# Causal attention on one core: q, k and the maximum stacked into one contraction, future keys cleared in the exponentials by GpSimd

## The chip, the cores and the metric

One core of one Trainium2 chip runs the whole program. The metric is the device time of one execution in microseconds (us), the median of several. Lower is better.

## The reference

Four blocks follow one another on x of 32 batches, 256 rows and 256 features: an attention over a context with 16 query heads and one shared key head, a feed-forward block with quantised activations, a second attention of the first kind, and a last block of causal attention with 16 heads of 16 features and then a mixture of four experts. The change lies in the causal attention, which computes, cut to what matters:

```
h = x_hat * n1_w                     # rms-normed rows of a layer-normed x
q, k, v = h @ wq.T, h @ wk.T, h @ wv.T      # 16 heads of 16
q, k = rms(q) * qn_w, rms(k) * kn_w         # per head
s = q @ k.T / 4,  -inf where key > query
o = softmax(s) @ v
x1 = x_hat + concat(o) @ wo.T        # its first 64 features get nothing added
```

## The kernel before, in words

`load_phase`, `mqa("A")`, `bit_ffn`, `mqa("C")`, `mha` and `experts` run one after the other. Each writes one instruction stream per engine by hand; semaphores tie the streams together. `mha` (L1019) is the causal attention. It takes one batch per step: 256 rows, so two tiles of 128 queries, two of 128 keys, 16 heads.

**Precision.** Products are made of numbers rounded to a short format (`F32R`) at one pass each. q and k are split on GpSimd into a high and a low part (`split`, L1243: cast and subtract into `QS` and `KS`), and a score is the sum of high x high, high x low and low x high (`PARTS`), three products with a contraction of 16 features.

**Two sets of scores.** `scores` (L1580) makes scores with queries on the partitions; `row_max` (L1447) on VectorE takes their negative maximum. `scores_t` (L1604) makes them again with keys on the partitions, adds the negative maximum, and `exps` (L1345) on ScalarE takes exponentials into `EX`, from which `values` (L1634) makes the output, with the sum of a row in a column of ones. Future keys are masked in both by a product of the identity with a mask matrix of -1e30 (`MASKQ` L1588, `MASKK` L1612), which also opens the accumulation.

**Slots.** There are 16 slots `s0` to `s15` of scores and 16 slots `t0` to `t15` of transposed scores a batch. A slot holds two heads and, by turns, one key tile or both: 256 or 512 columns. A group `x0` to `x7` on TensorE (`both`, L1623) makes two s slots and two t slots, in four row groups of the array of 32 rows each; two heads share 32 rows, so one of them must be zeroed: GpSimd writes `QE` and `KE`, copies of q and k times a mask of the even or odd head (`queries` L1224, `keys` L1234). The maxima are split in three 2-byte parts, transposed, evicted to `NMT` and added by a product with a selector `SEL` (L1619). PSUM has three banks for s, three for t and two work banks for everything else.

**The order.** Three strings set it. `MHA_PE` is TensorE's order of items in a step, `MHA_ACT` ScalarE's and `MHA_DVE` VectorE's. Step i makes the t slots of batch i, the s slots of batch i + 1, the projections of later ones (p0: transposed rows, p1 and p2: q and k, p3: v, p4 and p5: transposes of the normed q and k; R0 and R1 on VectorE and R on ScalarE: their root mean squares) and what is left of batch i - 1 (names with a minus: v1-, T0-, T1-, OT-, PR-). NM0 and NM1- carry the maxima's first and second half of heads. SP's queue only stores two results a batch (L1183, L1185).

**The first attention.** `mqa` already works as the causal attention will after the change: `split` there is followed by a store of q to memory (L432, L433), loads that stack it (`stack`, L443), and scores from one product with a contraction of 48 rows (L914), transposed scores from one of 50 rows (L932), the maximum among them.

Of the kernel before, what the change touches and what calls it, by code (L numbers as in the profile page):

```python
# [4 lines left out]
F32 = mybir.dt.float32  # L5
# [6 lines left out]
P = 128  # L12
# [41 lines left out]
MHA_PE = "x0 NM1- T0- x1 v1- x2 p3 T1- x3 p0 x4 p4 x5 p5 OT- x6 p1 NM0 x7 p2 v0 PR-"  # L54
MHA_ACT = "t0 t1 NM1- t2 t3 v1- R t4 t5 p3 t6 t7 p0 t8 t9 p4 t10 t11 p5 OT- t12 t13 p1 NM0 t14 t15 p2 v0"
MHA_DVE = "s0 s1 R0 s2 s3 T0- s4 s5 R1 s6 s7 T1- NM0 s8 s9 N s10 s11 PX- s12 s13 s14 s15 NM1 PR-"


class Kernel:
# [7 lines left out]
    def build(self):  # L67
        nc = self.nc
        with ExitStack() as c:
# [11 lines left out]
            self.PAIR = sb("pair_mask", [P, 2])  # L81
            self.SEL = sb("max_row_select", [P, P], BF16)
            self.STACK = sb("stack_marks", [P, 4])
            self.q_rows = [nc.dram_tensor(f"q_high_low{n}", (P, 3, 2, S), F32, kind="Internal").ap() for n in range(2)]
            self.nm_rows = [nc.dram_tensor(f"neg_max_rows{m}", (16, S), F32, kind="Internal").ap() for m in range(2)]
# [15 lines left out]
    def load_phase(self):  # L101
        nc, a = self.nc, self.a
        with ExitStack() as c:
# [5 lines left out]
            MARK = c.enter_context(nc.sbuf_tensor("select_column", [P, 1], F32))  # L109
# [32 lines left out]
            def _(dve):  # L142
# [8 lines left out]
                rows = self.IDF[:].rearrange("p (r c) -> p r c", r=4)  # L151
                for e in range(2):
                    nc.vector.tensor_reduce(self.PAIR[:, e:e + 1], rows[:, :, e * DK:(e + 1) * DK], AX.XY, ALU.add).then_inc(marks, 1)
                nc.vector.tensor_reduce(MARK[:], rows[:, :, 0:3], AX.XY, ALU.add).then_inc(marks, 1)
# [864 lines left out]
    def mha(self):  # L1019
        nc, a = self.nc, self.a  # L1020
        norm_on_vector, norm_on_scalar = self.norm_params(LN_EPS, EPS_RMS)
        with ExitStack() as c:
# [52 lines left out]
            w_bank_b = [self.PS[:, 6 + k, :].bitcast(BF16) for k in range(2)]  # L1075
# [5 lines left out]
            sq_step, ms_ready, ln_ready, rt_ready = sem("sq_step"), sem("ms_ready"), sem("ln_ready"), sem("rt_ready")  # L1081
            newton, qk_normed = sem("newton"), sem("qk_normed")
            split_step, ke_ready, qt_ready, vp_ready = sem("high_low"), sem("k_by_parity"), sem("q_by_parity"), sem("v_ones")
# [3 lines left out]
            xr_ready, x1_out = sem("xr_ready"), sem("x1_out")  # L1087
            y_ready, y_out = sem("y_ready"), sem("y_out")
# [6 lines left out]
            def there(i, x):  # L1095
# [6 lines left out]
                if x[0] == "t" or x == "v0":  # L1102
                    return 0 <= i < B
# [63 lines left out]
            N_CONST = 8  # L1167
# [3 lines left out]
            def _(sp):  # L1171
# [8 lines left out]
                def store(s):  # L1180
# [3 lines left out]
                    sp.wait_ge(y_ready, b + 1)  # L1184
                    sp.dma_start(self.out_rows[:, sl(2 * b, 2), :], YB[:]).then_inc(y_out, 16)  # L1185

                def step(s):
                    i = s[0]
                    if there(i, "PR-"):
                        store(s)  # L1190

                def tail(s):
                    store(s)
                    sp.wait_ge(y_out, 16 * B)
                    sp.wait_ge(x1_out, 16 * B)
# [1422 lines left out]
```

## Time and profile before

| | |
|---|---|
| median of 3 runs | 3971.84 us (3965.39 to 3976.39) |
| the profiled execution | 3985.52 us |
| its span, first to last instruction | 3983.7 us |
| TensorE (PE) busy | 3640.3 us, 91% |
| VectorE (DVE) busy | 2326.5 us, 58% |
| ScalarE (ACT) busy | 1911.8 us, 48% |
| GpSimd (POOL) busy | 942.2 us, 24% |
| the mean granted clock of TensorE | 0.955 of full |

Busy shares are averages over stages with different limits. The first attention lies at some 44 to 675 us, the feed-forward block at 710 to 1100, the second attention to 1843, the causal attention from there to 2721 and the experts after it. What a change in one stage is worth is read in that stage: from its windows, the time of one repetition, and the waits that end last.

### The profile page before, as it was taken

Reading aid. Unit: us, or ns where it says so; the run is one execution under the profiler, and the core shown is the slowest. Engines: PE = TensorE matmul, PEld = TensorE weight load, DVE = VectorE, ACT = ScalarE, POOL = GpSimd, SP = SyncE. Lnnn points to the kernel's source line nnn. Section 1 sums busy time; section 2 is a strip of 40 time slices with the busy share of each in tenths; the row PEclk is TensorE's granted clock in tenths of the full one; section 3 lists DMA queues with packets and bytes.
Section 4 is the critical chain, followed back from the end, with each engine's and each line's share of the span. In section 5 each row is a group of like instructions: output and inputs, shape, how many; then the busy total and the mean of one; then the engine's idle time right before and its main releaser. Section 6 shows DMA issues by size and latency. Waiting matters only on the chain. (4 is left out here: it accounts for less than half of the span.)

```text
span 3983.7 us, 78917 instructions
## 1 busy us (share of the span) xinstructions
PE 3640.3 (91%) x24682; PEld 2626.5 (66%) x24682; DVE 2326.5 (58%) x5371; ACT 1911.8 (48%) x3548; POOL 942.2 (24%) x2422
## 2 busy tenths in 40 slices
PE   4999997566679999996999999998999999999999
PEld 3666663344456666663566666666888888888888
DVE  5777775899847777774566666655333333333333
ACT  2666664788625555553455555553222222322222
POOL 2434341000023233232555555551000000000000
PEclk8999997788879999998899999998999999999999
DMA  5333331000022222220000000002010010001000
GB/s 160 103 102 106 104 105 54 1 0 0 3 77 91 88 89 92 86 89 15 12 21 19 18 21 21 21 22 98 17 32 16 16 32 17 16 17 33 16 17 16
DMA packets 160528, 185.56 MB, mean 47 GB/s; under 512 B 17936, under 2 KB 140816, under 8 KB 160400
## 3 DMA queue, kind: packets, MB, share of 16 engines
q1 hardware_dynamic: 160400, 183.82, 14.3%
q8 instruction: 85, 1.39, 0.1%
q14 instruction: 43, 0.35, 0.0%
HBM read 106.16 MB, written 77.59 MB: 46 GB/s over the span
## 5 line engine op out<-in xcount | busy, mean ns | idle before, releaser
L766 DVE TENSOR_REDUCE a_neg_max<-psum 128x2 f32<-128x512 f32 x512 | 328.2, 686 | 115.6 <-PE psum L914 111.0
L1453 DVE TENSOR_REDUCE d_neg_max<-psum 128x2 f32<-128x256 f32 (+1 forms) x512 | 261.3, 553 | 202.5 <-PE psum L1592 200.4
L766 DVE TENSOR_REDUCE c_neg_max<-psum 128x2 f32<-128x512 f32 x512 | 333.0, 685 | 67.3 <-PE psum L914 66.2
L665 ACT ACTIVATE c_exps<-psum 128x512 f32<-128x512 f32 x512 | 282.2, 596 | 101.0 <-PE psum L932 101.0
L1354 ACT ACTIVATE d_exps<-psum 128x512 f32<-128x512 f32 (+1 forms) x512 | 223.3, 488 | 221.7 <-PE psum L1619 220.2
L2544 PE MATMUL psum<-e_hidden_l,e_e_l_high 128*128 128x512 f32 x1024 | 321.1, 395 | 0.0
L665 ACT ACTIVATE a_exps<-psum 128x512 f32<-128x512 f32 x512 | 278.3, 595 | 6.9 <-PE psum L932 6.8
L2485 DVE SCALAR_TENSOR_TENSOR e_y<-psum,wts,e_y 128x192 f32<-128x192 f32 x256 | 107.0, 418 | 246.6 <-PE psum L2563 246.6
L2544 PEld LDWEIGHTS psum<-e_hidden_l,e_e_l_high 128*128 128x128 f32 x1024 | 192.8, 188 | 45.3
L2450 DVE CAST e_hidden_l<-e_hidden_f 128x512 fp32r<-128x512 f32 x160 | 70.9, 443 | 251.4 <-ACT e_hidden_f L2348 251.3
L1592 PE MATMUL psum<-d_k_by_parity,d_q_high_low 32*128 32x256 f32 (+1 forms) x1536 | 207.8, 374 | 0.0
L2348 ACT ACTIVATE e_hidden_f<-psum 128x512 f32<-128x512 f32 x160 | 94.6, 598 | 230.5 <-PE psum L2544 229.5
L1616 PE MATMUL psum<-d_q_by_parity,d_k_stationary 32*128 32x512 f32 (+1 forms) x1536 | 205.0, 370 | 0.0
L2544 PE MATMUL psum<-e_hidden_l,e_e_l_low 128*128 128x512 f32 x512 | 202.0, 395 | 0.0
L527 POOL TENSOR_TENSOR c_pool_dump<-c_pool_hold 128x1 f32<-128x1 f32 x288 | 57.2, 198 | 501.6 <-PE psum L957 209.0
L2563 PE MATMUL psum<-e_out_weights,e_hidden_e_up 128*128 128x192 f32 x1024 | 169.1, 326 | 0.0
L2563 PEld LDWEIGHTS psum<-e_out_weights,e_hidden_e_up 128*128 128x128 f32 x1024 | 166.1, 190 | 0.0
L2544 PE MATMUL psum<-e_xt,e_e_w_high 128*128 128x512 f32 x512 | 160.5, 395 | 0.0
L932 PE MATMUL psum<-c_q_stacked,c_k_stationary 50*128 50x512 f32 x512 | 142.7, 492 | 8.8 <-ACT c_exps L665 8.7
L1616 PEld LDWEIGHTS psum<-d_q_by_parity,d_k_stationary 32*128 32x128 f32 x1536 | 116.9, 184 | 47.7 <-issue 37.3
L1221 POOL TENSOR_TENSOR d_pool_dump<-d_pool_hold 128x1 f32<-128x1 f32 x320 | 62.1, 194 | 361.8 <-PE psum L1619 141.3
L2426 DVE TENSOR_REDUCE e_m<-e_logits 128x4 f32<-128x16 f32 x16 | 2.7, 170 | 242.8 <-ACT e_logits L2337 242.8
(382 smaller groups left out, 8977.5 us busy)
## 6 DMA issues: line engine op xcount, KB each, us to landing
a_q_stacked<-q_high_low SPq DMA_DIRECT2D x256, 96.0 KB, 2.2
c_q_stacked<-q_high_low SPq DMA_DIRECT2D x256, 96.0 KB, 2.2
q_high_low<-a_q_high_low SPq DMA_DIRECT2D x32, 512.0 KB, 2.7
q_high_low<-c_q_high_low SPq DMA_DIRECT2D x32, 512.0 KB, 2.7
x_all<-in_x_dram SPq DMA_DIRECT2D x4, 2048.0 KB, 15.9
a_ctx<-in_ctx_t_dram SPq DMA_DIRECT2D x32, 256.0 KB, 2.9
q_high_low<-a_q_high_low SPq DMA_DIRECT2D x32, 256.0 KB, 2.9
c_ctx<-in_ctx_t_dram SPq DMA_DIRECT2D x32, 256.0 KB, 2.8
```

Source lines behind the costliest of these rows:

```text
L665: s_.activation(EX[:, exp_slot(t)], st_bank[bank(n, t)], ACT.Exp).then_inc(exp_done, 1)
L766: v.tensor_reduce(NM[:, m, :, e, h], sc_bank[bank(n, u)].rearrange("p (t k) -> p t k", t=2), AX.X, ALU.max, negate=True).then_inc(sc_used, 1)
L932: mm(st_bank[bank(n, u)], KB[rows, n, c * P:(c + 1) * P], QST[rows, n, first:first + 2].rearrange("p h q -> p (h q)"), start=True, stop=Tr ...
L1354: s_.activation(EX[:, 4 * m + r, cols], st_bank[bank(n, t)][:, 0:256 if k else 512], ACT.Exp).then_inc(exp_done, 1)
L1453: v.tensor_reduce(NM[:, :, t, r, m], sc_bank[bank(n, u)][:, 0:512 if t else 256].rearrange("p (e k) -> p e k", e=2), AX.X, ALU.max, negate ...
L1592: i = mm(out, QS[rows, n, x, m, t * P:(t + 1) * P], KE[rows, y, m, :, 0:keys], start=False, stop=k == 2, skip_group_check=True)
L1616: mm(out, KT[rows, x, m, c * P:(c + 1) * P], QE[rows, y, m, :, first:S], start=False, stop=False, skip_group_check=True)
L2348: s_.activation(TMP[:, TMP_SLOT[n][k]], ring[at % RING], ACT.Gelu).then_inc(blk_used, 1)
L2450: v.tensor_copy(SPLIT[name][:, 0, b], TMP[:, slot]).then_inc(half_split, 1)
L2485: v.scalar_tensor_tensor(Y[:, t, M0:D], ob[m % 2], self.WTS[:, sl(4 * g + t, 1), e], Y[:, t, M0:D], ALU.mult, ALU.add).then_inc(o_used, 1)
L2544: i = mm(ring[at % RING], WT[name][x][:, cc, b * P:(b + 1) * P], rhs, start=cc == 0 and k == 0, stop=cc == chunks[name] - 1 and k == 2)
L2563: i = mm(ob[m % 2], PLAIN[src][:, cc, t * P:(t + 1) * P], WO[name][:, cc], start=cc == 0, stop=cc == 3)
```

## The change

One product per score replaces three. For it, q and k of a head lie stacked on 48 partitions: feature by feature, three rows each, q as (high, low, high) and k as (high, high, low). Two more rows of the stacked q, 48 and 49, hold the high and low part of the negative maximum, against two rows of ones in the stacked k. Two heads stand at partitions 0 and 64, so two products run at once instead of four.

[...] SP gets an order of its own, `MHA_SP`, with q3- and load1- for what is loaded a step later.

A slot is now one head with 384 columns: one key tile against all queries that may see it, the other against the late ones. Scores (s) still have the mask product. Transposed scores have none: GpSimd clears the exponentials of future keys after ScalarE has written them (`future`, eight a batch, items m0 to m7 in `MHA_POOL`), and `values` waits for that (`ex_masked`) in place of `exp_done`. `row_max` takes three maxima a slot and a minimum over two of them every eight slots. The t slots move two groups later: t12 to t15 are made in x0 and x1 of the next step.

```diff
-MHA_PE = "x0 NM1- T0- x1 v1- x2 p3 T1- x3 p0 x4 p4 x5 p5 OT- x6 p1 NM0 x7 p2 v0 PR-"
-MHA_ACT = "t0 t1 NM1- t2 t3 v1- R t4 t5 p3 t6 t7 p0 t8 t9 p4 t10 t11 p5 OT- t12 t13 p1 NM0 t14 t15 p2 v0"
-MHA_DVE = "s0 s1 R0 s2 s3 T0- s4 s5 R1 s6 s7 T1- NM0 s8 s9 N s10 s11 PX- s12 s13 s14 s15 NM1 PR-"
+MHA_PE = "T0- NM1- x0 x1 p3 v1- x2 p4 p5 x3 p0 x4 T1- x5 p1 x6 OT- x7 NM0 p2 PR- v0"
+MHA_ACT = "NM1- t12- t13- t14- t15- R v1- p3 t0 t1 p4 p5 t2 t3 p0 t4 t5 t6 t7 t8 p1 OT- t9 NM0 p2 t10 t11 v0"
+MHA_DVE = "T0- s0 R0 s1 R1 s2 s3 s4 s5 s6 s7 s8 s9 s10 s11 PX- T1- s12 s13 s14 s15 PR- N"
+MHA_POOL = "m6- m7- ones m0 split neg_max0 m1 m2 m3 neg_max1 m4 m5"
+MHA_SP = "NM1- q3- load1- store q0 NM0 q1 load0 q2 PR-"
...
+                def store(s, done):
+                    b, _, n = s
+                    sp.wait_ge(split_step, 4 * b + 4)
+                    sp.dma_start(self.k_rows[n][:, 0], KS[:, n, 0].bitcast(F32)).then_inc(rows_out, 16)
+                    sp.dma_start(self.k_rows[n][:, 1:3], KS[:, n].bitcast(F32)).then_inc(rows_out, 16)
+                    sp.dma_start(self.q_rows[n][:, 0:2], QS[:, n].bitcast(F32)).then_inc(rows_out, 16)
+                    sp.dma_start(self.q_rows[n][:, 2], QS[:, n, 0].bitcast(F32)).then_inc(rows_out, 16)
+                    sp.wait_ge(rows_out, done)
+
+                def stack(s, quarter):
+                    b, j, n = s
+                    m, pair = quarter // 2, quarter % 2
+                    if known(b, 2):
+                        sp.wait_ge(st_ready, 4 * (8 * (j - 1) + (4 * n + quarter + 1)))
+                    first = 4 * m + 2 * pair
+                    for stacked, source in ((QST, self.q_rows[n]), (KST, self.k_rows[n])):
+                        heads = source.rearrange("(e h d) k m s -> e m (d k) h s", e=2, h=4)
+                        for e in range(2):
+                            sp.dma_start(stacked[64 * e:64 * e + 3 * DK, n, first:first + 2].bitcast(F32),
+                                         heads[e, m, :, 2 * pair:2 * pair + 2]).then_inc(qk_in[m], 16)
...
+                def future(s, k):
+                    b, _, n = s
+                    m, h = k // 4, k % 4
+                    pool.wait_ge(exp_done, 16 * b + 2 * k + 2)
+                    hold(8 + 8 * n + k)
+                    pair = EX[:, 8 * m + h:8 * m + h + 5:4, 0:2 * P].rearrange("p e (c q) -> p e c q", c=2)
+                    g.affine_select(out=pair, in_=pair, compare_op=ALU.is_ge, fill=0.0, base=0,
+                                    pattern=[[0, 2], [0, 2], [1, P]], channel_multiplier=-1).then_inc(ex_masked, 1)
...
                 def scores(s, u):
...
-                        pe.wait_ge(ke_ready, 4 * b + 2 * m + 2)
+                        pe.wait_ge(qk_in[m], 128 * b + 128)
...
-                    rows = slice(32 * r, 32 * r + 32)
-                    for k, (x, y) in enumerate(PARTS):
-                        i = mm(out, QS[rows, n, x, m, t * P:(t + 1) * P], KE[rows, y, m, :, 0:keys],
-                               start=False, stop=k == 2, skip_group_check=True)
+                    rows = slice(64 * e, 64 * e + 3 * DK)
+                    mm(out[:, 0:S], QST[rows, n, 4 * m + h, P:S], KST[rows, n, 4 * m + h], start=False, stop=True, skip_group_check=True)
+                    yield
+                    mm(out[:, S:S + P], QST[rows, n, 4 * m + h, 0:P], KST[rows, n, 4 * m + h, 0:P],
+                       start=False, stop=True, skip_group_check=True).then_inc(sc_ready, 1)
...
                 def values(s, x):
...
-                    pe.wait_ge(exp_done, 16 * b + 8 * half + 8)
+                    pe.wait_ge(ex_masked, 8 * b + 4 * half + 4)
```

The constant memsets ahead of the stage change too: four of 32 partitions by 2048 elements for the rows of ones come in, those of `NMS` and `MASKK` go. The load phase drops the marks for the parity mask and the selector.

TensorE inside the loop, the group x1, first before and then in the change. L1616 and L1592 are the narrow products of t and s before; they go on alternating, twelve in all, and two of the selector (L1619) follow. In the change L1646 and L1648 are the products of s, L1662 and L1664 those of t:

```order
L1612 MATMUL psum<-d_mask_k,ident_b 128x2x128
L1588 MATMUL psum<-d_mask_q,ident_b 128x256
L1609 REGISTER_ALU
L1612 MATMUL psum<-d_mask_k,ident_b 128x2x128
L1585 REGISTER_ALU
L1588 MATMUL psum<-d_mask_q,ident_b 128x256
L1616 MATMUL psum<-d_q_by_parity,d_k_stationary 128x512
L1592 MATMUL psum<-d_k_by_parity,d_q_high_low 128x256
```

```order
L1642 MATMUL psum<-d_mask_q,ident_b 128x256
L1640 REGISTER_ALU
L1642 MATMUL psum<-d_mask_q,ident_b 128x256
L1646 MATMUL psum<-d_k_stacked,d_q_stacked 128x256 x2
L1648 MATMUL psum<-d_k_stacked,d_q_stacked 128x128 x2
L1659 REGISTER_ALU
L1662 MATMUL psum<-d_q_stacked,d_k_stacked 128x256
L1659 REGISTER_ALU
L1662 MATMUL psum<-d_q_stacked,d_k_stacked 128x256
L1664 MATMUL psum<-d_q_stacked,d_k_stacked 128x128 x2
```

Fourteen narrow products in four row groups have become eight in two, and the masks of the t slots are gone.

SP's queue inside the loop, in the change; before it held only the two stores of results. L1184 to L1187 are the item store, L1188 the wait for its landing, L1199 the loads q0 and then q1, with the maxima's store NM0 (L1205) between them:

```order
L1184 DMA k_high_low<-d_k_high_low 128x512
L1185 DMA k_high_low<-d_k_high_low 128x1024
L1186 DMA q_high_low<-d_q_high_low 128x1024
L1187 DMA q_high_low<-d_q_high_low 128x512
L1188 ISA
L1194 ISA
L1199 DMA d_q_stacked<-q_high_low 48x2x256 x2
L1199 DMA d_k_stacked<-k_high_low 48x2x256 x2
L1140 REGISTER_ALU
L1205 DMA neg_max_rows<-d_neg_max_t 16x256
L1194 ISA
L1199 DMA d_q_stacked<-q_high_low 48x2x256 x2
L1199 DMA d_k_stacked<-k_high_low 48x2x256 x2
```

Both quarters of loads that the next step's first scores need stand behind the store and its landing, and q1 behind the maxima's store as well.

GpSimd inside the loop, the start of a step: before, and then in the change from the clearing m7- to the split (L1299):

```order
L1221 TENSOR_TENSOR d_pool_dump<-d_pool_hold 128x1
L1230 TENSOR_SCALAR d_q_by_parity<-d_q_high_low,pair_mask 128x2x256 x2
L1231 COPY d_k_stationary<-d_k_high_low 128x2x256
L1235 ISA
L1237 ISA
L1221 TENSOR_TENSOR d_pool_dump<-d_pool_hold 128x1
L1240 TENSOR_SCALAR d_k_by_parity<-d_k_high_low,pair_mask 128x2x256 x2
```

```order
L1333 AFFINE_SELECT d_exps<-d_exps 128x2x256
L1140 ISA
L1135 ISA
L1288 TENSOR_TENSOR d_pool_dump<-d_pool_hold 128x1
L1309 COPY d_v_ones<-d_v_staged 128x32x16
L1330 ISA
L1288 TENSOR_TENSOR d_pool_dump<-d_pool_hold 128x1
L1333 AFFINE_SELECT d_exps<-d_exps 128x2x256
L1140 REGISTER_ALU
L1296 ISA
L1288 TENSOR_TENSOR d_pool_dump<-d_pool_hold 128x1
L1299 CAST d_k_high_low<-d_qk_t 128x512
```

The parity products and copies are gone, and clearings with a holding step each stand ahead of the ones and of the split.

## Rows read from the trace of the kernel before

**Rows 1.** Windows of 100 us: first attention, then the causal one; columns in the first row.
```profile
core 0: us, PE busy (x) PEld busy (x) DVE busy (x) ACT busy (x) POOL busy (x), PEclk, DMA share, GB/s
100.00:200.00 100.00, 97.55 (x703) 62.55 (x702) 75.49 (x154) 64.82 (x135) 39.94 (x113) 1.00 0.31 101
2100.00:2200.00 100.00, 99.98 (x1036) 63.98 (x1028) 61.82 (x141) 56.14 (x122) 56.37 (x125) 1.00 0.06 21
```
**Rows 2.** Timeline, VectorE: the step L1484, 19 batches apart (start, us, engine).
```profile
2111.44 0.55 DVE L1484 TENSOR_TENSOR d_x<-d_x,psum 128x384 f32<-128x384 f32 x1 [3.56 <-PE psum L1679]
...
2598.80 0.55 DVE L1484 TENSOR_TENSOR d_x<-d_x,psum 128x384 f32<-128x384 f32 x1 [3.57 <-PE psum L1679]
```
**Rows 3.** Timeline, TensorE, causal attention: parts of two groups of scores.
```profile
2402.71 0.27 PE L1612 MATMUL psum<-d_mask_k,ident_b 128*128 128x256 bf16 x1
...
2403.04 0.27 PE L1588 MATMUL psum<-d_mask_q,ident_b 128*128 128x256 bf16 x1
2403.24 0.38 PE L1616 MATMUL psum<-d_q_by_parity,d_k_stationary 32*128 32x256 f32 x1
...
2404.14 0.66 PE L1547 MATMUL psum<-ident_f,d_xn 128*128 128x128 f32 x4
2404.64 0.27 PE L1612 MATMUL psum<-d_mask_k,ident_b 128*128 128x256 bf16 x1
...
2406.37 0.63 PE L1547 MATMUL psum<-ident_f,d_qk 128*128 128x128 f32 x4
```
**Rows 4.** Timeline, TensorE, first attention: one group.
```profile
302.56 0.50 PE L932 MATMUL psum<-a_q_stacked,a_k_stationary 50*128 50x512 f32 x2
302.89 0.41 PE L914 MATMUL psum<-a_k_moving,a_q_stacked 48*128 48x256 f32 x4
303.23 0.66 PE L849 MATMUL psum<-ident_f,a_o 128*128 128x128 f32 x4
```
**Rows 5.** Groups by line, VectorE, whole span: busy us, mean ns, idle before.
```profile
L1453 DVE TENSOR_REDUCE d_neg_max<-psum 128x2 f32<-128x256 f32 (+1 forms) x512 | 261.3, 553 | 202.5 <-PE psum L1592 200.4
...
L1445 DVE TENSOR_TENSOR d_qk<-d_qk,d_qk_newton 128x1024 f32<-128x1024 f32 x32 | 39.6, 1238 | 1.1
L1429 DVE TENSOR_REDUCE d_qk_ms<-d_qk_sq 128x64 f32<-128x1024 f32 x32 | 38.6, 1206 | 14.3 <-ACT d_qk L1328 14.3
...
L1442 DVE TENSOR_TENSOR d_qk_newton<-d_qk_newton,d_qk_root 128x64 f32<-128x64 f32 x32 | 7.5, 234 | 1.1
```
**Rows 6.** Groups by line, ScalarE, whole span.
```profile
L1336 ACT ACTIVATE d_qk_t<-psum,d_part_w 128x512 f32<-128x512 f32 x64 | 44.1, 691 | 4.7 <-PE psum L1547 4.7
```
**Rows 7.** Groups by line and form, GpSimd, whole span.
```profile
L1221 POOL TENSOR_TENSOR d_pool_dump<-d_pool_hold 128x1 f32<-128x1 f32 x320 | 62.1, 194 | 361.8 <-PE psum L1619 141.3 <-ACT d_qk_t L1336 99.2 <-PE psum L1646 85.3
...
L1253 POOL TENSOR_TENSOR d_q_high_low<-d_qk_t,d_q_high_low 128x512 fp32r<-128x512 f32 x32 | 40.8, 1276 | 2.6
...
L1251 POOL CAST d_q_high_low<-d_qk_t 128x512 fp32r<-128x512 f32 x32 | 19.5, 609 | 0.0
...
L1215 POOL TENSOR_SCALAR_AFFINE_SELECT d_mask_q<-d_mask_q 128x128 bf16<-128x128 bf16 x1 | 0.3, 292 | 0.1
```
**Rows 8.** Timeline, SP's queue, first attention: store and first loads.
```profile
317.75 0.34 SPq L432 DMA_DIRECT2D q_high_low<-a_q_high_low  x1
...
321.15 0.81 SPq L443 DMA_DIRECT2D a_q_stacked<-q_high_low  x2
323.52 0.31 SPq L449 DMA_DIRECT2D neg_max_rows<-a_neg_max_t  x1
```
**Rows 9.** Windows of 0.5 us inside that store: the last columns are DMA share, GB/s.
```profile
320.00:320.50 0.50, 0.50 (x8) 0.50 (x6) 0.50 (x2) 0.00 (x0) 0.42 (x4) 1.00 0.98 389
```
**Rows 10.** The page's DMA issues: KB each, median us from issue to landing.
```profile
a_q_stacked<-q_high_low SPq DMA_DIRECT2D x256, 96.0 KB, 2.2
```
**Rows 11.** Timeline, TensorE, second stage: starts after idle times.
```profile
805.46 1.05 PE L2125 MATMUL psum<-b_w,b_q2t 128*128 128x256 bf16 x8 [1.48 <-ACT b_q2t L1830]
...
812.75 1.12 PE L2097 MATMUL psum<-ident_f,b_qa 128*128 128x128 f32 x4 [5.51 <-ACT b_qt L1818]
```

More of the change, by code:

```diff
@@ L1178, in _, with stored @@
                     sp.dma_start(PB[:, 2 + cc:3 + cc], a["L1_ffn_n1_w"][cc * P:(cc + 1) * P][:, None]).then_inc(w_in, 16)
-                def store(s):
+                def stored(i, k):
+                    if isinstance(i, int) and i > B - 2:
+                        return 96 * (B - 2) + 176 + 16 * k
+                    if isinstance(i, int) and i == B - 2:
+                        return 96 * i + 144 + 16 * (2 if k == 3 else k)
+                    return 16 * (6 * i + (9, 10, 14, 15)[k])
@@ new lines, in max_store, with max_load @@
+                def max_store(s, x):
+                    m = int(x[2])
+                    freed(sp, s, x)
+                    sp.dma_start(self.nm_rows[m], NMT[:, m]).then_inc(rows_out, 16)
+                def max_load(s, m, done):
+                    b, j, n = s
+                    if known(b, 1):
+                        sp.wait_ge(nm_in, 64 * (b - 1) + (32 * m + 64))
+                    elif m:
+                        sp.wait_ge(nm_in, 32)
+                    if known(b, 2):
+                        sp.wait_ge(st_ready, 8 * (4 * (j - 1) + (2 * n + m + 1)))
+                    sp.wait_ge(rows_out, done)
+                    rows = self.nm_rows[m].rearrange("(e k h) s -> e k h s", e=2, k=2)
+                    for e in range(2):
+                        first = 64 * e + 3 * DK
+                        sp.dma_start(QST[first:first + 2, n, 4 * m:4 * m + 4].bitcast(F32), rows[e]).then_inc(nm_in, 16)
@@ L1181, in store, with results @@
+                def results(s):
                     b = s[0] - 1
@@ new lines, in item @@
+                def item(x, s):
+                    i = s[0]
+                    if x[0] == "m" and there(i, x):
+                        future(at(s, -1) if x[-1] == "-" else s, int(x[1]))
+                    if x == "split" and there(i, "p5"):
+                        split(at(s, 2))
+                    elif x == "ones" and there(i, "s0"):
+                        ones(at(s, 1))
+                    elif x[:-1] == "neg_max" and there(i, "s0"):
+                        neg_max(s, int(x[-1]))
@@ L1296, in step, with tail @@
                 def step(s):
-                    i = s[0]
-                    queries(s, 1)
-                    if there(i, "s0"):
-                        keys(at(s, 1), 1)
-                        ones(at(s, 1))
-                        queries(at(s, 1), 0)
-                        neg_max(s, 0)
-                    if there(i, "p5"):
-                        split(at(s, 2))
-                        keys(at(s, 2), 0)
-                    if there(i, "NM1"):
-                        neg_max(s, 1)
-                steps(pool.Fori, prologue, step, lambda s: None)
+                    for x in MHA_POOL.split():
+                        item(x, s)
+                def tail(s):
+                    item("m6-", s)
+                    item("m7-", s)
+                steps(pool.Fori, prologue, step, tail)
             @block.scalar
@@ L1398, in tail @@
                 def tail(s):
-                    item("v1-", s)
-                    item("OT-", s)
+                    for x in MHA_ACT.split():
+                        if x[-1] == "-" and x != "NM1-":
+                            item(x, s)
                 steps(act.Fori, prologue, step, tail)
@@ L1703, in tail @@
                 def tail(s):
+                    for g in range(2):
+                        both(s, g)
                     for x in ORDER:
```

277 lines of the change are left out of this document (129 added, 148 removed).

## Prediction

> **What bounds the kernel now.** I read the page first (the table above): TensorE is busy 91% of the span and no other engine over 58%. The windows then show where the change lies. In its stage, the causal attention (some 1,844 to 2,720 us), TensorE is busy 99.98% of 100 us, while VectorE has 62%, ScalarE 56% and GpSimd 56%, and the DMA engines 0.06; in the first attention stage, which already works with stacked contractions, TensorE has 97.6%, VectorE 75% and the DMA engines 0.31 [rows 1]. So the stage is bound by TensorE's queue alone. One batch takes (2598.80 - 2111.44) / 19 = 25.65 us [rows 2]; the reader should note that the VectorE step in these rows waits 3.56 us for TensorE each time and holds up nobody.
>
> What TensorE does in those 25.65 us is in its timeline [rows 3]: four masks, 0.11 us apart (2402.71 to 2403.04), then twelve narrow products and two of the selector. One such group takes 1.43 us (2402.71 to 2404.14), one of the other kind 1.73 us (2404.64 to 2406.37). The eight groups of one repetition sum to 12.5 us. Everything else of the repetition (projections, transposes, values, output) is 13.15 us and stays.
>
> **TensorE's queue after the change.** A group now has two masks, two rounds of scores (256 and 128 columns) and two of transposed scores (256 and 128), each round a pair of products in two row groups at once. The nearest rows are the first attention stage's: two products of 512 columns and four of 256, 1024 columns one after the other, start at 302.56 and are off the engine at 303.23 [rows 4]: 0.67 us, of which 1024 / 2.4 GHz = 0.43 stream and 0.24 is changing from wide to narrow work and back. Going from a full-height mask to row groups costs 0.09 more (the mask at 2403.04 streams until 2403.15, the products begin at 2403.24, [rows 3]). With that, the same count gives 0.44 + 0.64 + 0.34 = 1.42 for the old narrow group, where the row has 1.43, and 1.63 for the other, where it has 1.73. For the new group: masks 0.22, streams 768 / 2.4 GHz = 0.32, switching 0.34, together 0.88. Bounds: 0.78 if the switching is as small as in the first stage, and 1.2 if a product of 128 columns costs as much as a 128-column transpose (four in 0.50, [rows 3]) and its weights hide nowhere. Eight groups are 7.0 instead of 12.5 us. The maxima's transposes are in 4-byte instead of 2-byte numbers: 0.1 us more. TensorE alone would need 25.65 - 12.5 + 7.0 + 0.1 = 20.3 us a batch.
>
> Here a rule speaks against the change. Both rounds of a group use the same two row groups, so a round's weights must come in over the round before. Four products of 256 columns in two such rounds take 0.34 us where 0.21 stream [rows 4], so at most 0.06 a round is exposed there, and I take that. The Trainium skill (TensorE: Matmul & The Clock Gate, Part 3: Packing small matmuls — row/col tiling) says that weight loads overlap running products only when the row group differs. By that rule the group would be the one of the rival on exposed weights below. The trace agrees only in part.
>
> **What the other engines gain and lose.** VectorE: each maximum reads 384 elements where they read 256 and 512 by turns, 0.55 us on the mean of both [rows 5], so the sum over a batch is unchanged, plus two short minima, 0.4 us with their waits: 16.3 us a batch. ScalarE: the same exponentials in other widths, and the two copies of the maxima are narrower: about 0.5 us less. GpSimd loses eight wide products by the parity masks, two copies and some rounding steps. It gains eight clearings of 512 elements. Their price has no row at this width. The select of 128 elements took 0.29 us and a cast of 512 took 0.61 [rows 7]; bounds are 0.29 and four times 0.29, 1.2. I take 0.61, since the select is the cast's kind of work, one input and one output. With 14 small holding steps of 0.19, the high-low split of q and k (two casts of 0.61, two subtractions of 1.26 to 1.28), the ones, and the maxima it has 13 us of work a batch. That fits beside all else; it is late in two places only, the last two clearings of a batch ahead of v1- and, more loosely, the fourth ahead of v0. I cost v1- at 0 to 0.5 us, and it lies inside the wait described next.
>
> **The new chain.** Before, q and k went from GpSimd's split straight to the products. Now both are stored to memory three times over and read back stacked. SP issues per batch four stores, sixteen loads of 96 KB, and the six small ones for the maxima, where it had only two for results. x0 of a step needs the load q1 of the step before; that load is behind the store, the store behind split, split behind the eviction of p5, p5 behind x2, x2 behind VectorE. That is a loop once round per batch. From x0 to the next x0:
> - x0 until its first scores are out 0.8; the maximum s0 0.55; the mean squares 1.21 + 0.2; s1 0.55; 0.4 until ScalarE has the roots, which stand behind four exponentials; four Newton steps of 0.22 with waits and the scaling of q and k 1.23, together 2.2; s2 0.55, which frees the bank that x2 needs: 6.5 [rows 5]. TensorE's own work in that time (x0, x1, p3, v1-) is 5.0 us, so it waits 1 to 1.5 us at x2.
> - the rest of x2 0.75, the transposes p4 and p5 0.95, the last eviction 0.69 and its queue 0.5: 2.9 [rows 3, 6].
> - hold and split on GpSimd: 0.19 + 2 x 0.61 + 1.26 + 1.28 + waits 0.1 = 4.05 [rows 7].
> - the store. In the first stage 768 KB went out: issued at 317.75, the next step at 321.15, with the DMA engines busy 0.98 at 389 GB/s in between [rows 8, 9]. So 2.0 us of the 3.3 are transfer at the engines' limit. The new store is 1.5 MB: 1.3 + 4.05 = 5.35.
> - four loads of 0.40 each, the maxima's 0.31, three more issues, and the last load 2.2 from issue to landing: 1.6 + 0.35 + 1.2 + 2.2 = 5.35 [rows 8, 10].
> - small gaps between all of these, taken at 0.65.
>
> Sum 24.8 us, 4.5 more than TensorE's own 20.3. So the queue is not what binds any more, and the gain falls from 5.3 to 0.85 us a batch: **31 x 0.85 = 26 us**. The stage's ends cost some back: longer memsets ahead of the first norm, the first store and loads before the first scores, and a tail that still holds x0 and x1's turned half and their exponentials. I put them at 7 us less 0.5 for the steps dropped from the load phase (0 to 15). Net: 20 us less. Against the profiled execution (3985.5 us) that is 3965.5; that run lies 13.7 over the median of the three, so the forecast is **3952 us**. With 24.3 to 25.3 for the loop it is 3936 to 3968.
>
> **Rivals.**
> *The loop is looser than that* (faster still). For it: TensorE's own part between x0 and p5's eviction is 7.7, not 9.4, if VectorE's roots are in time; the four stores may overlap better; the gaps may be nothing. The loop then takes 22.5 us, TensorE waits 2, and the time is 31 x 3.15 - 6.5 = 91 us less: 3881. Against it: VectorE's steps in the row add up without any wait of mine. Chance 0.17.
> *Exposed weights* (no change). If each of the four rounds waits 0.09 us for its weights, as the first one behind a mask does [rows 3], a group costs 0.88 + 4 x 0.09 less what I have counted of it, 1.2 us: 23 us for TensorE alone, and three groups of it lie in the loop, 0.6 longer: 25.4. 31 x 0.25 less 6.5 leaves 3971. This is the case that the Trainium skill's page (TensorE: Matmul & The Clock Gate, Part 3) speaks for. Chance 0.15, with all else that ends near here.
> *The DMA legs grow* (slower). The place is the store and the loads q0 and q1. A batch now moves 3.6 MB instead of 0.5, at 145 GB/s on average, two fifths more than in the first stage [rows 1], where a load landed after 2.2 us [rows 10]. If each of the two landings in the loop takes 0.75 us more under its own traffic, the loop is 26.3 us: 31 x 0.65 + 6.5 = 27 more, 3999. With the ends' 6.5 us, 25.45 us a batch breaks even, and from 25.8 it is slower by 0.3%. For it: three quarters of the loop's DMA time are extrapolated. Against it: the engines are at their limit only during the store, when nothing else is in flight. Chance 0.17.
> *The clock* (slower). TensorE will now stand still 1.5 to 2 us ahead of x0 and again at x2. In the second stage it stood still 1.48 us and the eight products after it ran in 1.05; after 5.51 us four transposes took 1.12 [rows 11] where [rows 3] has 0.66, half speed. My gaps are near the first, so I expect no fall. If one came each batch, x0 to v1- at half speed would cost 4 us: some 4060. Chance 0.05.
> That the change does not do what it says is no case here: the listing has every old narrow product gone and the new ones in place.
>
> **How the numbers follow.** A measurement of this kernel can tell about 0.3%, 12 us, from no change. The forecast has 0.46. Faster by over 0.3%: the forecast's 0.46 less 0.04 for its upper edge, and the looser loop's 0.17: 0.59. Within 0.3%: 0.15 and that 0.04: 0.19. Slower: 0.17 and 0.05: 0.22. The range reaches from 3878, which takes in the middle of the looser loop, to 4002, past the grown DMA legs; outside are the clock and the lower half of the looser loop, with a little of the upper tail.
>
> **What would show it.** One batch at 24.8 us by VectorE's output row. TensorE's busy share in the stage near 0.82 to 0.85, its groups near 0.88 us. TensorE idle ahead of the first mask of x0, released by the DMA of the stacked q or k, 1.5 us or more each batch, and ahead of x2's second mask, released by the maxima. SP waiting some 4 us for the landing of the stores. The select of 512 elements near 0.6 us. If x0 waits for no DMA, the loop is wrong; if TensorE is busy 95% or more, its groups are dearer than I hold; if x2 does not wait, the first leg is.

## The result and the profile after

The changed kernel takes 4031.05 us (median of 4 runs, 4025.19 to 4034.90) where the kernel before took 3970.89 beside it (3965.39 to 3976.39): a ratio of 1.015, 95% interval 1.0131 to 1.0169. It is slower, and slower than the range of the prediction allowed. The traced execution before spent 16.7 us more than that of after in the last stage, which the change does not touch, so what follows compares batches and medians, not spans.

First the page of the changed kernel: its span, and the rows of TensorE and of the clock in the 40 slices.

```profile
span 4023.4 us, 75738 instructions
...
PE 3548.9 (88%) x22484; PEld 2596.0 (65%) x22506; DVE 2371.1 (59%) x5431; ACT 1891.5 (47%) x3548; POOL 879.3 (22%) x2359
...
PE   4999996556589999996888888887999999999999
...
PEclk8999998888789999997898998997999999999999
```

The busy share fell from 91% to 88%, and slices 20 to 27, inside the changed stage, now have a TensorE row of 8 and a clock row of 8 or 9. Windows of the stage show both (us, busy us of each engine, then granted clock, DMA share and GB/s); they answer to [rows 1].

```profile
2100.00:2200.00 100.00, 87.11 (x740) 58.26 (x732) 63.48 (x144) 52.49 (x117) 48.50 (x120) 0.91 0.40 133
2100.00:2560.00 460.00, 395.43 (x3310) 264.63 (x3303) 292.67 (x657) 233.05 (x525) 212.01 (x525) 0.91 0.42 137
```

TensorE was 99.98% busy at clock 1.00 there. Now it is 86% busy, over the 460 us, at a mean clock of 0.91 (the granted clock, as a share of 2.4 GHz). With the two levels of 1.2 and 2.4 GHz that is (1 - 0.91) / 0.5 = 18% of the time at half clock, some 5 us of each batch. One batch by VectorE's output row, as in [rows 2] (count, durations, first and last start):

```profile
L1545 DVE SCALAR_TENSOR_TENSOR d_y<-d_x,tanh_gates,x_all x17: 777/781/782, 2115.5 to 2552.8; 128x512 f32<-128x512 f32 x17
```

(2552.8 - 2115.5) / 16 = 27.33 us, where it was 25.65. 31 x 1.68 = 52 us of the 60 that the medians differ by. What TensorE waited for in the same 460 us (us in total, times, longest):

```profile
PE psum L1642 <- DMA d_k_stacked<-k_high_low: 32.2, 17, 2.0
PE psum L1714 <- ACT d_o_raw L1414: 13.6, 17, 0.8
PE psum L1604 <- ACT d_v_staged L1384: 13.0, 17, 0.8
PE psum L1642 <- DVE d_neg_max L1507: 2.5, 8, 0.3
```

So 1.9 us a batch go to the DMA of the stacked k ahead of x0, 0.8 to ScalarE's copy of v0 just ahead of that, 0.8 to its copy of v ahead of p4. In every other batch x1 also waits 0.3 us for VectorE's maximum (as at 2149.02, ahead of x1's second mask); x2 waits for no maxima at all. One batch in TensorE's timeline, from T0- to p4, and one later group (start, us, idle before it and what ended that):

```profile
2117.11 0.65 PE L1714 MATMUL psum<-ident_f,d_o_raw 128*128 128x128 f32 x4 [0.81 <-ACT d_o_raw L1414]
2117.60 0.38 PE L1733 MATMUL psum<-ident_f,d_neg_max_parts 128*16 128x128 f32 x2
2119.91 0.61 PE L1642 MATMUL psum<-d_mask_q,ident_b 128*128 128x256 bf16 x2 [1.92 <-DMA d_k_stacked<-k_high_low]
...
2121.49 0.79 PE L1642 MATMUL psum<-d_mask_q,ident_b 128*128 128x256 bf16 x2
...
2123.26 3.36 PE L1628 MATMUL psum<-d_wqkv,d_xnt 128*128 128x256 f32 x8
2126.55 1.51 PE L1693 MATMUL psum<-d_exps,d_v_ones 128*32 128x256 f32 x32
2127.99 0.39 PE L1642 MATMUL psum<-d_mask_q,ident_b 128*128 128x256 bf16 x2
...
2129.75 1.06 PE L1604 MATMUL psum<-ident_f,d_qk 128*128 128x128 f32 x8 [0.77 <-ACT d_v_staged L1384]
...
2132.06 0.38 PE L1642 MATMUL psum<-d_mask_q,ident_b 128*128 128x256 bf16 x2
...
2132.98 0.66 PE L1714 MATMUL psum<-ident_f,d_o_raw 128*128 128x128 f32 x4
```

And the clock in the same stretch (third number from the end):

```profile
2112.00:2116.00 4.00, 4.00 (x40) 2.59 (x42) 1.13 (x3) 1.98 (x5) 1.89 (x8) 1.00 0.52 172
2116.00:2120.00 4.00, 1.27 (x19) 0.70 (x11) 2.32 (x8) 0.97 (x2) 0.77 (x1) 0.90 0.54 153
2120.00:2124.00 4.00, 4.00 (x22) 2.83 (x23) 2.54 (x4) 1.51 (x4) 0.78 (x2) 0.50 0.73 225
2124.00:2128.00 4.00, 4.00 (x41) 2.68 (x40) 3.17 (x7) 0.63 (x3) 0.78 (x2) 0.74 0.34 102
2128.00:2132.00 4.00, 3.23 (x36) 2.60 (x33) 1.70 (x5) 3.46 (x7) 1.53 (x5) 1.00 0.00 0
```

The reader should read the two together. T0- comes after 0.81 us of waiting and takes 0.49, NM1- takes 0.4, x0 comes after another 1.92. By then the clock has fallen: 0.50 from 2120 to 2124. x0 takes 1.58 us (2119.91 to 2121.49) and x1 1.77, where a group at full clock takes 0.92 (2132.06 to 2132.98); the eight products of p3 take 3.36 where they take 1.99 in e1 (2122.51, in e1's rows further down). At 2126.55 v1- runs at its usual 1.51. By the shares in these windows the half clock lasts 0.8 + 4.0 + 2.1 = 6.9 us here; in the next batch it is 3.4 us (0.74 from 2148 to 2152 and 0.83 from 2152 to 2156), and such long and short stretches follow each other through the stage.

### The profile page after: what moved, and what is told of

It is laid out like the page before. It is cut to its first block and busy times, and to the rows that moved or that the text cites. A ratio compares the mean times of both kernels' runs of the same rounds, so it can differ in the third digit from the quotient of the medians.

```text
span 4023.4 us, 75738 instructions
## 1 busy us (share of the span) xinstructions
PE 3548.9 (88%) x22484; PEld 2596.0 (65%) x22506; DVE 2371.1 (59%) x5431; ACT 1891.5 (47%) x3548; POOL 879.3 (22%) x2359
## 5 line engine op out<-in xcount | busy, mean ns | idle before, releaser
L1507 DVE TENSOR_REDUCE d_neg_max<-psum 128x3 f32<-128x384 f32 x512 | 264.2, 553 | 198.2 <-PE psum L1648 197.9
L1405 ACT ACTIVATE d_exps<-psum 128x384 f32<-128x384 f32 x512 | 227.6, 492 | 189.6 <-PE psum L1664 187.7
L1288 POOL TENSOR_TENSOR d_pool_dump<-d_pool_hold 128x1 f32<-128x1 f32 x448 | 89.1, 199 | 514.7 <-ACT d_exps L1405 316.5
L1642 PE MATMUL psum<-d_mask_q,ident_b 128*128 128x256 bf16 x512 | 115.4, 295 | 72.4 <-DMA d_k_stacked<-k_high_low 63.9
L1333 POOL TENSOR_SCALAR_AFFINE_SELECT d_exps<-d_exps 128x512 f32<-128x512 f32 x256 | 176.6, 690 | 0.0
L927 PE MATMUL psum<-a_q_stacked,a_k_stationary 50*128 50x512 f32 x512 | 132.9, 499 | 2.0 <-ACT a_exps L660 2.0
```

The source lines that it names most:

```text
L927: mm(st_bank[bank(n, u)], KB[rows, n, c * P:(c + 1) * P], QST[rows, n, first:first + 2].rearrange("p h q -> p (h q)"), start=True, stop=Tr ...
L1288: g.tensor_tensor(POOL_DUMP[:, k:k + 1], POOL_HOLD[:], POOL_HOLD[:], ALU.add)
L1333: g.affine_select(out=pair, in_=pair, compare_op=ALU.is_ge, fill=0.0, base=0, pattern=[[0, 2], [0, 2], [1, P]], channel_multiplier=-1).the ...
L1405: s_.activation(EX[:, 8 * m + 4 * e + h], st_bank[bank(n, t)][:, 0:384], ACT.Exp).then_inc(exp_done, 1)
L1507: v.tensor_reduce(NM[:, m, :, e, h], sc_bank[bank(n, u)][:, 0:384].rearrange("p (g k) -> p g k", g=3), AX.X, ALU.max, negate=True).then_in ...
L1642: mm(out[:, P:3 * P].rearrange("p (t k) -> p t k", t=2), self.IDB[:], MASKQ[:, None].broadcast_to((P, 2, P)), start=True, stop=False, skip ...
```

## Experiments

Batches below come from the same row as above, in 2,100 to 2,560 us; ratios are to the kernel before on the same chip. The two theories at the start: **CLOCK**, the half clock behind the waits costs what the forecast lacks; **LOOP**, the chain over the stores and loads is that long by itself. Batch, clock and wait are read from one traced run of each kernel, the ratio from all of its runs.

| kernel | ratio (95%) | batch, us | mean clock | wait ahead of x0, us a batch |
|---|---|---|---|---|
| changed | 1.0150 (1.0131 to 1.0169) | 27.33 | 0.91 | 1.9 |
| e1_busy_wait | 1.0034 (1.0023 to 1.0046) | 25.48 | 1.00 | 0.1 |
| e5_busy_half | 1.0144 (1.0111 to 1.0177) | 26.30 | 0.96 | 1.0 |
| e8_busy_t0 | 1.0122 (1.0105 to 1.0139) | 26.64 | 0.94 | 1.9 |
| e10_busy_both | 1.0096 (1.0074 to 1.0118) | 26.48 | 0.96 | 1.0 |
| e3_q1_first | 1.0130 (1.0105 to 1.0155) | 27.29 | 0.89 | 1.6 |
| e9_before_pause | 1.0553 (1.0535 to 1.0570) | 32.89 | 0.91 | 4.3 |
| e4_no_clear | 1.0129 (1.0112 to 1.0146) | 27.28 | 0.91 | 1.9 |
| e2_k_first | 0.9890 (0.9863 to 0.9917) | 23.84 | 0.99 | 0 |
| e6_all | 0.9829 (0.9806 to 0.9851) | 22.85 | 1.00 | 0 |
| e7_all_t0 | 0.9838 (0.9822 to 0.9853) | 23.34 | 1.00 | 1.0 |
| e12_all_no_clear | 0.9819 (0.9791 to 0.9847) | 22.82 | 1.00 | 0 |
| e11_all_p3 | 0.9780 (0.9760 to 0.9800) | 22.40 | 1.00 | 0 |

**e1_busy_wait: the wait filled.** In the scores of x0, ahead of the wait for the stacked q and k:

```diff
+ if u == 0:
+     for _ in range(8):
+         mm(out[:, 0:512]..., self.IDB[:], MASKQ[:, None].broadcast_to((P, 4, P)), start=True, stop=False, ...)
  if u % 8 == 0:
      pe.wait_ge(qk_in[m], 128 * b + 128)
```

> Eight products of 512 columns of the mask (8 x 0.21 = 1.7 us) are put between the maxima's transposes and x0's wait for the stacked q and k; they write into the bank that x0's own first mask then starts anew. The DMA loop is untouched. Theory CLOCK (the half clock that follows the wait costs 2.5 to 3 us of the 27.3 us of a batch, and the loop without it is about 24.8 us): the wait ahead of x0 shrinks to under 0.5 us, the granted clock stays at 1.00, a batch takes 24.5 to 25.3 us, and the kernel 3950 to 3975 us. Theory LOOP (the chain over store and loads is 27.3 us by itself, and the clock falls in time that was lost anyway): within 10 us of 4031, whatever the clock does. If the products make the wait longer instead (they cover 1.7 of 1.9 us, so they should not), 4040 to 4080.

```profile
2100.00:2560.00 460.00, 418.79 (x3693) 272.96 (x3685) 315.24 (x704) 247.43 (x559) 229.07 (x560) 1.00 0.45 147
```

```profile
PE psum L1646 <- DVE d_neg_max L1507: 19.1, 36, 0.8
PE psum L1718 <- ACT d_o_raw L1414: 14.4, 18, 0.8
PE psum L1646 <- DMA d_k_stacked<-k_high_low: 2.6, 10, 0.3
```

3981.82 us and 25.48 us a batch. Eight useless products take 1.85 us off each batch, and the clock stays at 1.00 in these 460 us. CLOCK holds and LOOP fell in its strong form. In all it is less than 31 x 1.85 = 57 us: the medians differ by 4031.05 - 3981.82 = 49. At least part of that gap is at the stage's start, where e1's first three batches still take 28.2, 27.5 and 27.6 us at a mean clock of 0.94 (1955 to 2040 us). But the batch is not the 24.8 us of the forecast either: even with a full clock the loop only just equals the 25.65 us of before. The price of 2.5 to 3 us was too high; part of what TensorE loses at half clock is returned as a shorter wait, for VectorE's maxima at x1 and x2, which it now meets (19.1 us in 18 batches: 0.3 at x1 and 0.75 at x2 in each; against 2.5 in 17, all of it at x1).

**e9_before_pause: the kernel before with a pause.** No store, no stacked load; SP fetches 1 KB when PR- is done, and x0 of the next step waits for it.

```diff
+ filled(sp, at(s, -1), "PR-")
+ sp.dma_start(PING[:], a["D_part_w"]).then_inc(w_in, 16)
...
+ if slots[0] == 0 and known(s[0], 2) and there(s[0], "x0"):
+     pe.wait_ge(w_in, 16 * (s[0] + (NW - 1)))
```

> The kernel BEFORE the change, with one pause per batch: SP fetches 1 KB when PR- is done, and x0 of the next step waits for it. There is no store, no stacked load and no clearing in it. The pause is some 2.2 us (issue to landing). If a pause costs only its length: 30 x 2.2 = 66 us more than before, ratio 1.017. Theory CLOCK: half clock follows it as in the changed kernel, where half clock lasted 3.6 to 6.4 us, which costs 1.8 to 3.2 more on a queue that is always busy: 30 x (2.2 + 1.8 to 3.2) = 120 to 162 us, ratio 1.030 to 1.041, and a mean clock under 0.93 in the stage's windows.

```profile
2100.00:2560.00 460.00, 399.53 (x3687) 250.32 (x3688) 226.58 (x517) 202.02 (x434) 205.64 (x462) 0.91 0.05 16
```

```profile
PE psum L1616 <- DMA d_ping_dump<-in_D_part_w_dram: 60.2, 14, 4.6
```

4185.22 us, 217 more than before, over the expected. The pause was 60.2 / 14 = 4.3 us, not 2.2: that term was mis-sized. The fetch itself is near the 2.2 (issued at 2122.00, x0's first mask at 2124.18), but SP issues it only 2.05 us after TensorE's last product has ended (2119.95), and that was left out. The rest is as CLOCK has it, though behind a pause twice as long as the changed kernel's wait: a batch is 32.89 - 25.65 = 7.24 us longer, 4.3 of it waiting and 2.9 behind it. At a mean clock of 0.91, 18% of 32.89 us or 5.9 us are at half clock, and half of them would be 3.0. The Trainium skill (TensorE: Matmul & The Clock Gate, Part 1, HAM oscillation) prices time at half clock in this way, at half its length; this trace agrees where TensorE is the bound, and the changed kernel, whose 5 us cost 1.85, lies under it.

**e5, e8, e10: which wait counts.** e5 puts four products in place of e1's eight; e8 puts four ahead of T0- instead; e10 has both.

> As e1 but with four mask products (0.85 us) in place of eight, so that some 1.0 us of the wait ahead of x0 stays. If the fall needs the whole 1.9 us, the clock stays at 1.00, and time and batch are those of e1 (25.5 us, ratio to before 1.003). If it falls in every batch as in the changed kernel: 27.3 us and a ratio near 1.015. In between: a mean clock of 0.93 to 0.97, 26 to 27 us.

> Four mask products (0.85 us) fill the 0.8 us that TensorE waits for ScalarE's copy ahead of T0-; the wait of 1.9 us ahead of x0 stays as it was. If the 1.9 us alone bring the clock down, nothing changes: mean clock 0.90, 27.3 us a batch, ratio 1.013 to 1.016. If it takes the two waits together, as e7 hints (waits of 1.0 and 1.0 us there, clock 1.00), the clock stays near 1.00 and a batch takes some 25.5 us, ratio near 1.003.

> The changed kernel with four mask products ahead of T0- and four ahead of x0: as many as in e1, placed in both waits. About 1.0 us of waiting is left ahead of x0 and nothing ahead of T0-, where e5 had 1.0 and 0.8 and its clock fell in part of the batches. If both waits count, the clock is 1.00 in every window and the ratio is that of e1, 1.003; if only the wait ahead of x0 counts, it is that of e5, 1.014.

The windows of the three, in this order, and the waits of e8:

```profile
2100.00:2560.00 460.00, 407.29 (x3489) 268.73 (x3489) 303.69 (x682) 242.13 (x546) 222.51 (x551) 0.96 0.43 141
```

```profile
2100.00:2560.00 460.00, 407.29 (x3457) 267.69 (x3456) 300.57 (x676) 238.14 (x537) 218.87 (x540) 0.94 0.42 139
```

```profile
2100.00:2560.00 460.00, 421.89 (x3546) 274.12 (x3549) 302.27 (x681) 240.70 (x545) 221.49 (x548) 0.96 0.43 142
```

```profile
PE psum L1642 <- DMA d_k_stacked<-k_high_low: 31.5, 17, 2.0
PE psum L1604 <- ACT d_v_staged L1384: 10.0, 13, 0.8
PE psum L1642 <- DVE d_neg_max L1507: 7.9, 20, 0.8
```

All three lie between: the clock fell in part of the batches. e8, with no wait ahead of T0- and 1.9 us ahead of x0, is at 0.94, so the one wait is enough in many batches, and without the other it falls less often than in the changed kernel (0.91). e5 and e10 differ by the wait ahead of T0- alone and have the same clock, 0.96, so my reading that both waits are needed fell. Whether e10 is the faster of the two is not shown: their intervals overlap, and e5's trace is of its fastest run (4005.76 us; the others take 4007 to 4040), which is why its batch looks better than its ratio. e7, below, has two waits of 1.0 us a batch and a clock of 1.00, while e10 has one ahead of x0, 0.6 at x1 and x2, 0.5 at p4, and falls. Neither one wait's length nor their sum tells these apart, and I have no rule for it: what decides whether a wait of 1 to 2 us brings the clock down stays open.

**e3_q1_first: half a microsecond off the loop.** SP's order becomes "... store q0 q1 NM0 load0 q2 PR-".

> SP issues the loads of q1 before the maxima's store NM0 instead of after it. The load that x0 waits for lands 0.4 to 0.5 us earlier. LOOP: 31 x 0.45 = 14 us less, 4017. CLOCK: the same 14 us if 1.45 us of waiting still bring the clock down (4017, half clock in each batch), or some 3950 to 3960 if they don't (clock 1.00 in most batches).

```profile
2100.00:2560.00 460.00, 402.66 (x3319) 268.10 (x3317) 293.92 (x657) 232.02 (x523) 210.59 (x523) 0.89 0.42 136
```

```profile
PE psum L1642 <- DMA d_k_stacked<-k_high_low: 26.6, 17, 1.7
```

4020.18 us. The wait is 0.3 us shorter (26.6 us in 17 batches, where the changed kernel has 32.2), the clock is lower (0.89), and the batch the same, 27.29. What a shorter leg gave was lost to more time at half clock: (1 - 0.89) / 0.5 = 22% of a batch, 6.0 us, where the changed kernel has 5. The ratio's interval overlaps the changed kernel's, so a gain is not shown. A small repair looks worthless here, though the same edit is part of the best version below.

**e2_k_first: the store in two parts.**

```diff
- sp.wait_ge(split_step, 4 * b + 4)
+ sp.wait_ge(split_step, 4 * b + 2)
  sp.dma_start(self.k_rows[n][:, 0], ...)
  sp.dma_start(self.k_rows[n][:, 1:3], ...)
+ sp.wait_ge(split_step, 4 * b + 4)
  sp.dma_start(self.q_rows[n][:, 0:2], ...)
```

> SP stores k's parts as soon as GpSimd has split k, and waits for q's parts only ahead of the two stores of q: 768 KB, some 2 us, leave the chain from the split to the landing. CLOCK: the wait ahead of x0 (1.9 us) goes nearly to nothing, the clock stays at 1.00 through x0 to v1-, and a batch takes 23 to 24 us: 3900 to 3930 us. LOOP: 2 us less a batch and the half clock as before, 25.3 us: 3965 to 3975. If GpSimd or the exponentials hold TensorE and not the DMA, no change.

```profile
2100.00:2560.00 460.00, 417.65 (x3791) 278.92 (x3790) 337.66 (x754) 264.42 (x599) 243.48 (x595) 0.99 0.48 157
```

```profile
PE psum L1643 <- DVE d_neg_max L1508: 20.5, 39, 0.8
PE psum L1715 <- ACT d_o_raw L1415: 15.2, 19, 0.8
```

3926.97 us, 1.1% under before. Its 768 KB of k go out while GpSimd still splits q; the wait for the DMA is gone, with it the half clock, and x1 and x2 wait for VectorE's maxima instead, 1.1 us a batch: mostly the wait that the prediction had put at x2.

**e4_no_clear: GpSimd's clearings left out.** The items m0 to m7- go, and the values wait for the exponentials.

> GpSimd's clearing of future keys is left out (the output then has future keys in it), and the values wait for the exponentials themselves. CLOCK and LOOP both: the clearings lie beside the chain, within 10 us of 4031. Rival CLEARING (the last two clearings hold up v1-, the ones, ScalarE's copy of v and so p4, where TensorE waits 0.77 us): 31 x 0.7 = 22 us or more less, 4009 or under.

4020.60 us: 10 under the changed kernel, with overlapping intervals, and the same batch (27.28). The copy of v ahead of p4 was not late because of the clearings. The same was left out of e6 to see whether it matters once the clock is full:

> e6 with GpSimd's clearing of future keys left out (the output then has future keys in it). If the clearings are off the path even in the fast version, as e4 found for the changed kernel (10 us), the time is within 10 us of e6. Rival: GpSimd is nearer to the path now (split, ones and clearings share it), and 15 us or more go.

3896.48 against 3895.39: nothing. The 256 clearings, 0.69 us each, are hidden in either version.

**e6, e7, e11: towards a better version.** e6 has e2's and e3's edits and two more:

```diff
- MHA_DVE = "T0- s0 R0 s1 R1 s2 s3 ..."
+ MHA_DVE = "T0- s0 R0 s1 s2 R1 s3 ..."
- VS = sb("v_staged", [P, 2, H, DK])
+ VS = sb("v_staged", [P, 2, 2, H, DK])
- if known(b, 1):
-     act.wait_ge(vp_ready, b)
+ if known(b, 2):
+     act.wait_ge(vp_ready, b - 1)
```

> k stored first, q1's loads ahead of NM0, VectorE's Newton steps and scaling (R1) after the maximum s2 that frees x2's bank, and v staged in two buffers so that ScalarE's copy waits for no ones. In e2 TensorE waits 1.02 us a batch for maxima at x1 and x2 and none for the DMA. CLOCK and LOOP alike: x2's wait (0.75) goes, p4 may wait some 0.3 for the scaling instead: 23.1 to 23.4 us a batch where e2 had 23.7, 31 x 0.5 = 15 us under e2, 3905 to 3915. If R1's delay brings the DMA wait back on TensorE by over 1 us, the clock falls again: 3960 or more.

3895.39 us, under the expected 3905 to 3915, with 22.85 us a batch. The three edits that it adds to e2 were not run one by one, so what each gives is not shown. It still waits 0.4 us for the copy of v ahead of p4 and 0.8 ahead of T0-. e7 puts x0 between NM1- and T0- (and s0 ahead of T0- on VectorE), e11 keeps e6's order and puts p3 ahead of v1- on ScalarE:

> e6 with x0 between NM1- and T0-, and VectorE's s0 ahead of T0-: the 0.8 us that TensorE waits for ScalarE's copy of v0 ahead of T0- are covered by NM1- and x0. TensorE then has only short waits: 22.4 to 22.8 us a batch, 15 to 25 us under e6, 3885 to 3900. x0 is now asked for 0.5 us earlier, so its DMA wait may come back by up to 0.7; if that brings the clock down, 3950 or more.

> e6 with ScalarE's copy of v ahead of its copy of v1-'s result instead of behind it, which the second buffer of staged v allows. In e6 TensorE waits 0.4 us a batch for that copy ahead of p4; that wait goes: 21.8 us a batch where e6 had 22.2, 12 us under e6, some 3883, ratio near 0.980. If the copy of v1-'s result, now 0.6 us later, holds up p5 or T1- instead: no change to e6 (0.983).

e7 was a miss: 3903.31 us and 23.34 a batch. Its wait ahead of T0- went, but x0 waits 1.0 us for the DMA again and p4 1.0 us for the scaling of q and k. e11 takes 3885.18 us (3878.09 to 3888.80), 2.2% under before, which makes it the fastest here (the 22.2 and 21.8 us of its expectation were means that took in the stage's last, shorter steps; the difference of 0.4 is what came):

```profile
L1546 DVE SCALAR_TENSOR_TENSOR d_y<-d_x,tanh_gates,x_all x21: 752/777/781, 2105.8 to 2553.8; 128x512 f32<-128x512 f32 x21
```

```profile
PE psum L1715 <- ACT d_o_raw L1415: 16.7, 21, 0.8
PE psum L1643 <- DVE d_neg_max L1508: 6.2, 21, 0.3
PE psum L1605 <- DVE d_o L1525: 1.9, 10, 0.2
PE psum L1734 <- ACT d_qk L1381: 0.2, 1, 0.2
```

(2553.8 - 2105.8) / 20 = 22.40 us, of which (16.7 + 6.2 + 1.9 + 0.2) / 20.5 = 1.2 are waits.

## Why the prediction was wrong

**The step that failed is the rival on the clock**, "My gaps are near the first, so I expect no fall", with a chance of 0.05. I took one row of another stage, where 1.48 us of standing still were followed by full speed [rows 11], for the rule of this one. Here 1.9 us ahead of x0, 0.8 ahead of T0- and 0.9 us of work between brought half clock in each batch. e1 sizes it: 1.85 us a batch in the steady part, 49 us on the medians. e9 shows the same fall in a kernel without any of the change, behind pauses of 4.3 us. The rival's own price, 4 us a batch, was too high: a single fall lasted 3.4 or 6.9 us, and TensorE got part of it back from shorter waits. Its sum is wrong as well: 31 x 4 us on top of 3952 are 4076, not 4060.

**The loop's length was the second miss**, by a size and not by its kind. In e1, with the clock full, its legs can be read against the forecast: from x0 to x2's freed bank 6.8 us (2120.18 to 2126.95) where I had 6.5; to the start of the split 3.3 (2.9); the split 4.0 (4.05); the store 5.4 (5.35), as [rows 8, 9] promised; q0, NM0, q1 and the landing 6.0 (5.35). That is 25.5 us. I had 24.15 and 0.65 for gaps, 24.8. The legs' rows in e1, of TensorE, GpSimd and SP:

```profile
2120.18 0.39 PE L1646 MATMUL psum<-d_mask_q,ident_b 128*128 128x256 bf16 x2
...
2122.51 1.99 PE L1628 MATMUL psum<-d_wqkv,d_xnt 128*128 128x256 f32 x8
...
2126.95 0.28 PE L1646 MATMUL psum<-d_mask_q,ident_b 128*128 128x256 bf16 x1 [0.75 <-DVE d_neg_max L1507]
...
2145.70 0.39 PE L1646 MATMUL psum<-d_mask_q,ident_b 128*128 128x256 bf16 x2 [0.23 <-DMA d_k_stacked<-k_high_low]
```

```profile
2130.22 0.20 POOL L1288 TENSOR_TENSOR d_pool_dump<-d_pool_hold 128x1 f32<-128x1 f32 x1 [0.53 <-ACT d_qk_t L1388]
```

```profile
2134.24 0.35 SPq L1184 DMA_DIRECT2D k_high_low<-d_k_high_low  x1
...
2135.61 0.96 SPq L1187 DMA_DIRECT2D q_high_low<-d_q_high_low  x1
2139.67 0.81 SPq L1199 DMA_DIRECT2D d_q_stacked<-q_high_low  x2
...
2141.54 0.37 SPq L1205 DMA_DIRECT2D neg_max_rows<-d_neg_max_t  x1
2142.03 0.82 SPq L1199 DMA_DIRECT2D d_q_stacked<-q_high_low  x2
2142.89 0.90 SPq L1199 DMA_DIRECT2D d_k_stacked<-k_high_low  x2
```

The legs are 1.4 us over their forecast, and the gaps of 0.65 cover half of that. The last leg has 0.7 of the 1.4, spread over it: four issues took 1.87 where I had 1.6, NM0 to q1 0.49 (0.35), the next three issues 1.3 (1.2), and the last load 2.4 (2.2). Net of the gaps the loop is 0.7 us longer, 31 x 0.7 = 22 us. Of the 79 us between 3952 and 4031, e1 takes away 49; 30 remain, of which the longer loop is 22. The last 8 are not read from rows; e1's half clock in the stage's first batches is part of them.

In the changed kernel the first two of these legs are longer. x0 to x2 took 8.1 us (2119.91 to 2127.99, x2's first mask), since TensorE did x0, x1 and p3 at half clock. x2 to the split (2132.00) took 4.0, with 0.77 us of waiting for ScalarE's copy of v ahead of p4, which e1 does not have. That is 1.3 and 0.7 us over e1, together the 1.85 within 0.2.

**Right**: that the queue no longer binds and the loop does, released at x0 by the DMA of the stacked k; the groups (0.92 us in the changed kernel at full clock, 2132.06 to 2132.98, forecast 0.88, so the rival on exposed weights, with 1.2, fell); the select (0.64 alone, 0.69 on the mean, forecast 0.61); the ends, as far as they are known (60 - 52 = 8 us, forecast 6.5; this is a remainder of two products and medians, not read from rows, and some half clock at the start is in it). **Mis-sized without effect**: TensorE alone needs 22.4 - 1.2 = 21.2 us a batch by e11, not 20.3 (and the eight old groups are 4 x (1.43 + 1.73) = 12.6 us, not 12.5). SP waited 2.9 us for the stores' landing and not 4, because it was busy issuing for 2.3 of the 5.4 us: its fourth store takes 0.96 us to issue where the first took 0.35 (2135.61 and 2134.24, above). **Not foreseen**: x2 does not wait for maxima in the changed kernel, since half clock delays TensorE more. By the prediction's own sign ("if x2 does not wait, the first leg is") the first leg was wrong, and it was: 8.1 us, not 6.5. With the clock full, in e1, the wait is there (0.75 us, forecast 1 to 1.5). And ScalarE's copy of v, which stands behind GpSimd's ones and they behind v1-, costs 0.77 us ahead of p4. It is there when v1- is late, and gone in e1.

## What to carry to other kernels

Work that leaves TensorE's queue is worth nothing if a chain through other engines and the DMA comes round once per iteration and is as long as the queue was: write that chain down leg by leg, and cut it (here: store what is ready first) before counting the gain. A TensorE queue that was 100% busy and now waits 1 to 2 us per iteration can pay for the wait and for half clock behind it; if the wait can't be removed, try filling it with work, even useless work (e1). Filling half of it gained little here (e5). One gap elsewhere at full clock is no evidence that the next one is free.

## What the runs showed of the hardware

The clock fell behind waits of 1.0 to 1.9 us, and in some batches but not in others at the same wait (e5, e8, e10: mean clock 0.94 to 0.96), while it stayed at 1.00 with e7's two waits of 1.0 us and e11's of up to 0.8, and at 0.99 with e2's of up to 0.8. Half clock did not cost half its length everywhere: 2.9 us for 5.9 in e9, where TensorE's queue is the bound, and 1.85 for 5 in the changed kernel, where a loop through other engines is. Three kernels whose waits ahead of x0 are 1.6 to 1.9 us, the changed one, e3 and e4, take 27.28 to 27.33 us a batch: once the clock falls in each batch, a small gain elsewhere did not show.
